# 18 groups of destinations through the dense pair table in six blocks of three, 124 nodes to a group, 105 units in front

**Profiler page.** How to read it: one execution, slowest core, us unless ns; L and a number is a source line. 1 busy time by engine, 2 the same in 40 slices (tenths; PEclk the granted TensorE clock), 3 DMA queues, 4 the chain that set the end, 5 groups by cost and what they waited for, 6 DMA issues and landing times.

```text
span 2439.9 us, 33760 instructions
## 1 busy us (share of the span) xinstructions
PE 1933.8 (79%) x10594; PEld 1445.7 (59%) x10595; DVE 895.9 (37%) x2673; ACT 395.6 (16%) x1060; POOL 1697.6 (70%) x1681
## 2 busy tenths in 40 slices
PE   1184954899888977767999999999964737999998
PEld 0072423555555666665666666666653626999997
DVE  7992200222122233423233333233246683333332
ACT  6201000000000001100000000000014563444443
POOL 1687777777777777765777777777758624666675
PEclk9997987999999998888999999999975558999999
DMA  9997323666566544445666666666572136888895
GB/s 327 328 324 255 127 61 90 183 178 183 177 180 177 169 121 135 136 114 171 184 187 184 185 181 185 184 182 187 156 224 81 60 107 167 208 214 207 212 212 126
DMA packets 263542, 431.40 MB, mean 177 GB/s; under 512 B 38800, under 2 KB 147023, under 8 KB 263279
## 3 DMA queue, kind: packets, MB, share of 16 engines
q1 hardware_dynamic: 180591, 253.79, 33.5%
q0 software_dynamic: 81088, 173.80, 27.5%
q10 hardware_dynamic: 1728, 2.13, 0.3%
HBM read 339.36 MB, written 91.16 MB: 176 GB/s over the span
## 4 chain that ended last, share of the span: by engine, by line
POOL 58%; issue 18%; PE 15%; DMA 5%; DVE 3%; SPq 1%; ACT 1%; POOLq 0%; DVEq 0%; ACTq 0%
POOL arena L571 44%; POOL pair_weights L556 10%; PE psum L1626 6%; PE psum L1634 6%; POOL ACC L587 2%; DMA out_dram<-ACC 2%; DMA pair_weights<-zeros 2%; POOL edge_cols L592 1%; PE psum L1617 1%; SPq L412 0%; PE psum L1575 0%; DVE ACC L1202 0%; DMA ACC<-rows_for_experts,ACC 0%; PE psum L1431 0%; DMA arena<-conv_rows,edge_cols 0%
## 5 line engine op out<-in xcount | busy, mean ns | idle before, releaser
L571 POOL DMA_INDIRECT arena<-conv_rows,edge_cols x1120 | 1066.1, 952 | 359.9 <-issue 359.9
L1507 PEld LDWEIGHTS psum<-arena 128*128 128x128 f32 x4480 | 593.3, 199 | 400.5 <-issue 329.9
L1507 PE MATMUL psum<-arena 128*128 128x128 f32 x4480 | 633.7, 287 | 215.6 <-DMA arena<-conv_rows,edge_cols 176.9
L1472 PE MATMUL psum<-arena,X 128*128 128x512 f32 x1568 | 736.1, 597 | 41.7 <-DMA arena<-pair_weights 32.7
L1472 PEld LDWEIGHTS psum<-arena,X 128*128 128x128 f32 x1568 | 274.7, 193 | 258.6 <-issue 225.7
L556 POOL DMA_INDIRECT pair_weights<-scale_b,mean_b x224 | 249.4, 1113 | 132.0 <-issue 68.0
L1105 DVE TENSOR_TENSOR ACC<-ACC,psum 128x256 f32 x80 | 33.8, 422 | 787.1 <-PE psum L1507 785.3
L1081 DVE TENSOR_SCALAR arena<-iota,edge_cols 128x128 f32<-128x128 f32 x1120 | 295.7, 361 | 6.1 <-issue 5.9
L637 POOL DMA_INDIRECT out_dram<-ACC x105 | 167.1, 1592 | 109.8 <-DMA out_dram<-ACC 77.0
L1626 PE MATMUL psum<-ACC,arena 128*128 128x128 f32 x1680 | 206.3, 276 | 0.2 <-DVE ACC L1320 0.2
L1634 PE MATMUL psum<-arena,ACC 128*128 x840 | 198.7, 380 | 0.7 <-ACT ACC L779 0.7
(11 more groups left out here) (282 smaller groups left out, 1351.4 us busy)
## 6 DMA issues: line engine op xcount, KB each, us to landing
arena<-pair_weights SPq DMA_DIRECT2D x329, 256.0 KB, 2.9
arena<-in_L_ffn_W_dram SPq DMA_DIRECT2D x113, 512.0 KB, 4.4
pair_weights<-zeros SPq DMA_DIRECT2D x4, 12544.0 KB, 83.0
arena<-conv_rows,edge_cols POOLq DMA_INDIRECT x1120, 3.1
arena<-pair_weights SPq DMA_DIRECT2D x9, 1792.0 KB, 7.7
conv_rows<-X SPq DMA_DIRECT2D x14, 896.0 KB, 6.0
X<-in_x_dram SPq DMA_DIRECT2D x12, 896.0 KB, 10.9
rows_for_experts<-ACC SPq DMA_DIRECT2D x7, 910.0 KB, 4.3
```

The costliest lines, as they stand in the source:

```text
L571: pool.indirect_dma_start(G[:, n * D:(n + 1) * D], None, y_tab[layer], bass.IndirectOffsetOnAxis(srcT[:, t:t + 1], 0)).then_inc(gathered[n ...
L1472: ins = m.matmul(bank(6 + c, BW), X[:, t * D + c * P:t * D + (c + 1) * P], table, start=(t == 0), stop=(t == NT - 1))
L1507: ins = m.matmul(bank(2 * (k % 2) + c, P), G[:, n * D + c * P:n * D + (c + 1) * P], S[:, n * P:(n + 1) * P], start=(j == 0), stop=(j == GT ...
```

**Starting point.**

| | before |
|---|---|
| median of 3 runs | 2447.93 us (2446.02 to 2448.87) |
| profiled execution | 2441.69 us, span 2439.9 us |
| PE busy | 1933.8 us (79%) |
| POOL busy | 1697.6 us (70%) |
| DVE busy | 895.9 us (37%) |
| ACT busy | 395.6 us (16%) |
| granted TensorE clock, mean | 0.918 |

**Reference program.**

```python
x = x + gnn(layernorm(x), [src, dst], edge_weight, ...)      # x: (6250, 256), src/dst: (100000,)

def gcn_conv(x, src, dst, w, W, b, n):
    xw = x @ W
    deg = segment_sum(w, dst, n)
    dinv = where(deg > 0, rsqrt(deg), 0.0)
    norm = dinv[src] * w * dinv[dst]
    return segment_sum(xw[src] * norm[:, None], dst, n) + b
...
out = relu(gcn_conv(x, ...)); out = gcn_conv(out, ...)       # two layers over the same edges
out = batchnorm(out); out = relu(out + identity)
...
# x = x + sum over the two best of 8 experts of weight * (gelu(xn @ W1 + b1) @ W2 + b2)
```

**Patch.** The dense table takes 18 groups in place of 16, in six blocks of three in place of four of four. A group's destinations take 124 columns in place of 128, so a unit is 128x372 in place of 128x512, and a layer has 6 x 49 = 294 units. 38 groups are gathered in place of 40, and 252 tiles are scattered in place of 224. In layer 0, 105 units run ahead in place of 63; then 8 units go to a group, in layer 1 25 units to 3 groups. The table is zeroed in pieces of 217 elements in place of 256. The table in DRAM grows from 4 x 49 x 128 x 512 to 6 x 49 x 128 x 372 cells.

```diff
--- before.py
+++ after.py
@@ -15,8 +15,10 @@
 GT = 14
 OH = 8
 WIN = 448
-DG = 16
-BG = 4
+DG = 18
+BG = 3
+WD = 124
+ZC = 217
 RW = 256
 HALO = 48
 MAXIN = 40
@@ -78,12 +80,12 @@
     NB = DG // BG
     DT = DG * GT
     DR = DT * P // RW
-    BW = BG * P
+    BW = BG * WD
     CELLS = NB * NP * BW
     UNITS = NB * NT
     PACE = GT * P * N // E
     GG = NG - DG
-    assert NG % (2 * DQ) == 0 and DQ * GT * P <= 2 * GT * D + 2 * GT * P + ASLOTS * BG * P
+    assert NG % (2 * DQ) == 0 and DQ * GT * P <= 2 * GT * D + 2 * GT * P + ASLOTS * BW
     RH = HALO + RW + HALO
     HW = RW // 2
     assert HW == P
@@ -120,8 +122,8 @@
         assert 11 * RW <= 2 * GT * P
         at += 2 * GT * P
         A_in = arena[:, at:at + ASLOTS * BW]
-        early_at = [A_in] + [G[:, h * GT * D:(h + 1) * GT * D] for h in range(2)]
-        assert GT * D == ASLOTS * BW
+        early_at = [A_in] + [G[:, h * GT * D:h * GT * D + ASLOTS * BW] for h in range(2)]
+        assert GT * D >= ASLOTS * BW
         rows_at = at + ASLOTS * BW
         src_h, dst_h, w_h, key_h = [arena[:, rows_at + n * RH:rows_at + (n + 1) * RH] for n in range(4)]
         src_h, dst_h = src_h.bitcast(I32), dst_h.bitcast(I32)
@@ -285,10 +287,10 @@
 
         LOADS = 9
         ROW_LOADS = 8
-        BEFORE = (63, 0)
+        BEFORE = (105, 0)
         assert BEFORE[0] % ASLOTS == 0 and NT % ASLOTS == 0 and (UNITS - BEFORE[0]) % ASLOTS == 0
         SETS = -(-NT // 4)
-        PER_GROUP = ((5, 1), (16, 3))
+        PER_GROUP = ((8, 1), (25, 3))
         TURN_LAG = 3
 
         def region(q):
@@ -420,8 +422,8 @@
 
                 sp.wait_ge(pads_set, 5)
                 for b in range(NB):
-                    sp.dma_start(pairs[b * NP * BW:(b + 1) * NP * BW, :].rearrange("(p r c) o -> p r (c o)", p=P, c=D),
-                                 zeros[:, :].unsqueeze(1).broadcast_to([P, NP * BW // (P * D), D])).then_inc(filled[b], 16)
+                    sp.dma_start(pairs[b * NP * BW:(b + 1) * NP * BW, :].rearrange("(p r c) o -> p r (c o)", p=P, c=ZC),
+                                 zeros[:, 0:ZC].unsqueeze(1).broadcast_to([P, NP * BW // (P * ZC), ZC])).then_inc(filled[b], 16)
                 sp.dma_start(rows_x[NP:NP + P, 0:D], zeros[:, :]).then_inc(spare_zeroed, 16)
                 sp.dma_start(rows_x[NP:NP + P, D:DX], zeros[:, 0:DX - D]).then_inc(spare_zeroed, 16)
 
@@ -530,7 +532,7 @@
                                 pattern=[[-1, P]], channel_multiplier=1)
                 g.affine_select(out=before[:, :], in_=before[:, :], compare_op=ALU.is_ge, fill=1.0, base=0,
                                 pattern=[[-1, P]], channel_multiplier=1)
-                g.iota(cell_at.rearrange("p (b k t) -> p b k t", b=NB, t=GT), [[NP * BW // P, NB], [1, BG], [0, GT]], base=0,
+                g.iota(cell_at.rearrange("p (b k t) -> p b k t", b=NB, t=GT), [[NP * BG, NB], [1, BG], [0, GT]], base=0,
                        channel_multiplier=0, allow_small_or_imprecise_dtypes=True)
                 g.iota(spare_at, [[P, DT]], base=0, channel_multiplier=1,
                        allow_small_or_imprecise_dtypes=True).then_inc(cells_at, 1)
@@ -833,7 +835,7 @@
 
                 v.tensor_reduce(bad[:, 0:1], dst_rel[:, 0:ET], AX_X, ALU.max)
                 chain(v.tensor_reduce(bad[:, 1:2], dst_rel[:, 0:ET], AX_X, ALU.min))
-                chain(v.tensor_scalar(bad[:, 2:3], bad[:, 0:1], float(P - 1), None, ALU.is_gt))
+                chain(v.tensor_scalar(bad[:, 2:3], bad[:, 0:1], float(WD - 1), None, ALU.is_gt))
                 chain(v.tensor_scalar(bad[:, 3:4], bad[:, 1:2], 0.0, bad[:, 2:3], ALU.is_lt, ALU.add))
 
 
@@ -902,7 +904,7 @@
                     cells = slice(h * DR, (h + 1) * DR)
                     chain(v.scalar_tensor_tensor(out=cell[:, cells], in0=by_half(bank(4, EC, 2)[:, 0:DT], h), scalar=float(BW),
                                                  in1=by_half(dst_rel[:, 0:DT], h), op0=ALU.mult, op1=ALU.add))
-                    chain(v.scalar_tensor_tensor(out=cell[:, cells], in0=by_half(cell_at, h), scalar=float(P),
+                    chain(v.scalar_tensor_tensor(out=cell[:, cells], in0=by_half(cell_at, h), scalar=float(WD),
                                                  in1=cell[:, cells], op0=ALU.mult, op1=ALU.add))
                     chain(v.scalar_tensor_tensor(out=hop[:, cells], in0=by_half(spare_at, h), scalar=float(CELLS),
                                                  in1=cell[:, cells], op0=ALU.add, op1=ALU.subtract))
@@ -1078,7 +1080,7 @@
                         def build(k):
                             for j in range(GT):
                                 n, t = k % 2 * GT + j, (DG + k) * GT + j
-                                v.tensor_scalar(S[:, n * P:(n + 1) * P], iota[:, 0:P], dst_rel[:, t:t + 1],
+                                v.tensor_scalar(S[:, n * P:n * P + WD], iota[:, 0:WD], dst_rel[:, t:t + 1],
                                                 wT[:, t:t + 1], ALU.is_equal, ALU.mult).then_inc(s_ready, 1)
 
                         def base_of(k):
@@ -1092,8 +1094,8 @@
                                     dve.wait_ge(dense_used, UNITS * layer + (b + 1) * NT)
                                 dve.wait_ge(added, GG * layer + so_far[0])
                                 dve.wait_ge(dense_added, n)
-                                a = acc[:, :, bass.ds(at, P)]
-                                v.tensor_tensor(a, a, psum[:, 6:8, k * P:(k + 1) * P], ALU.add).then_inc(dense_added, 1)
+                                a = acc[:, :, bass.ds(at, WD)]
+                                v.tensor_tensor(a, a, psum[:, 6:8, k * WD:(k + 1) * WD], ALU.add).then_inc(dense_added, 1)
                             so_far[1] += BG
 
                         def add_group(k):
@@ -1101,8 +1103,8 @@
                             dve.wait_ge(summed, GG * layer + k + 1)
                             dve.wait_ge(added, GG * layer + k)
                             dve.wait_ge(dense_added, DG * layer + so_far[1])
-                            a = acc[:, :, bass.ds(at, P)]
-                            v.tensor_tensor(a, a, psum[:, 2 * (k % 2):2 * (k % 2) + 2, 0:P], ALU.add).then_inc(added, 1)
+                            a = acc[:, :, bass.ds(at, WD)]
+                            v.tensor_tensor(a, a, psum[:, 2 * (k % 2):2 * (k % 2) + 2, 0:WD], ALU.add).then_inc(added, 1)
                             so_far[0] += 1
 
                         so_far = [0, 0]
@@ -1504,8 +1506,8 @@
                                 if j % 2 == 0:
                                     pe.wait_ge(gathered[n // 2], 32 * (GG // 2 * layer + k // 2 + 1))
                                 for c in range(KC):
-                                    ins = m.matmul(bank(2 * (k % 2) + c, P), G[:, n * D + c * P:n * D + (c + 1) * P],
-                                                   S[:, n * P:(n + 1) * P], start=(j == 0), stop=(j == GT - 1))
+                                    ins = m.matmul(bank(2 * (k % 2) + c, WD), G[:, n * D + c * P:n * D + (c + 1) * P],
+                                                   S[:, n * P:n * P + WD], start=(j == 0), stop=(j == GT - 1))
                                 if j == GT - 1:
                                     ins.then_inc(summed, 1)
                                 for d in range(units * j // GT, units * (j + 1) // GT):
```

**Effect.** The edit cost 3.6% of the run time.

| | before | changed |
|---|---|---|
| median | 2447.42 us (8 runs, 2446.02 to 2451.29) | 2538.45 us (8 runs, 2529.99 to 2540.21) |
| ratio | | 1.0364 (95% interval 1.035 to 1.0377) |
| span of the profiled execution | 2439.9 us | 2546.7 us |
| granted TensorE clock, mean | 0.918 | 0.892 |

The account below looks back on a forecast made before the run. GpSimd's issue of indirect DMAs was to set the pace, with TensorE becoming the bound in layer 1. About -4 us in layer 0 and -20 us in layer 1, less a microsecond or two, gave 2425 us (2406 to 2444).

Parts of the forecast that it names:

- the last term of my sum: Start of the kernel: the larger fill in smaller pieces makes the start slower by a microsecond or two.
- 4 us saved in layer 0: Layer 0, net of more scatters, an earlier first scatter and fewer gathers: about -4 us.
- the 105 units that now run ahead: Layer 0: they fit into the 51 us wait before the first gathered group and the later start of the gathers.
- The strongest way to the other side: Passes of 372 columns take 340 ns; layer 1 takes 718 us, scatters eat layer 0's gain: about 2463 us.
- 28 more scatters for +35 us: Layer 0, ahead of the gathers: 1.26 us each, 35 us more; an earlier first scatter may return some 4 us.
- Two groups less to gather in layer 0 for -35 us: Layer 0: 28 gathers fewer, -35 us; TensorE keeps up at 16.5 us against GpSimd's 17.6 us.
- Layer 1 for -20 us: Layer 1: TensorE becomes the bound at 17.9 us a group for 35.3 groups; net about -20 us.

Follow-up runs that it names:

- run 14: Not a label of a follow-up run: the words belong to one VectorE operation behind the gathers, executed 14 times on 128x896 tiles.

**Why the prediction was wrong.**

I predicted 2425 us (2406 to 2444) and got 2538.45 us, 3.6% slower than before where about 1% faster was forecast.

**The main cause.** The change zeroes its table in DRAM in pieces of 217 elements, 868 B to a packet, in place of 1024 B. In these pieces the DMA engines wrote 173 GB/s between 60 and 120 us, where they had written 329 GB/s before. The zeroing, and behind it on the same queue the store of X's rows and the early table loads, came about 200 us later (first early load issued at 405 us in place of 206 us). The early units on TensorE hold the buffer that the gathered rows need, so GpSimd, ready at 448 us, waited 98.2 us for them and began to gather at 546.1 us in place of 390.7. The scatters had ended late as well, 28.9 us later than with 1024 B pieces (last start 446.9 us and 418.0 us), since each block must be zeroed before it is scattered into. With nothing but the pieces put back to 1024 B the changed kernel took 2411.96 us, 0.9852 of the kernel before: 126 us of the changed kernel's time hang on the length chosen for a piece of zeros.

**Why 868 B is slow.** Not because it is short: pieces of 768 B, at multiples of 256 B, ran at 303 GB/s, and the kernel took 2412.88 us. Pieces of 992 B, all of them at multiples of 32 B and every second one at no multiple of 64 B, ran at 321 GB/s. Pieces of 1024 B that begin 4 B behind a multiple of 1024 B ran at 191 GB/s, with a kernel of 2502.41 us. Worked out from these rates with all 16 engines busy (16 times the length over the rate), a piece takes 50 ns at 1024 B on the grid (the grid: multiples of 32 B, counted from the start of the table), 41 ns at 768 B, 86 ns at 1024 B off the grid and 80 ns at 868 B. (The rates count all traffic of that stretch, of which the zeroing is nearly all.) Off the grid a piece of 1024 B costs 36 ns more on 50. Between the 41 ns and the 50 ns on the grid, a piece of 868 B would take some 45 ns by its length (an estimate), so its 80 ns are 36 ns more as well. That 868 B pieces are slow by their place is carried over from this, since no run wrote pieces of 868 B on the grid. What the memory or the engine does in that time the runs don't show. The kernel before, zeroed in 784 B pieces, ran at 245 GB/s, 51 ns a piece and only about 10 ns more than its length would give; each of these pieces has one of its two ends on the 32 B grid, and whether they lose less for that stays open.

The Trainium skill (Collectives: The Full Stack, Rules for kernel authors) has buffers of collectives 32-byte aligned, which it says prevents a read-modify-write in hardware. The traces of these plain DMAs agree on the grid: 321 GB/s on it, 191 GB/s off it; no run here shows whether a read-modify-write is the reason. The Trainium skill (DMA: Bandwidth & Descriptors, Specifications) also sets a line at a size: from 512 B up a transfer can go at the full rate, and below it a read-modify-write happens. The 868 B pieces are above that line, and the rate still fell to 173 GB/s, so the size alone doesn't decide.

**The step that failed** is the last term of my sum. To 4 us saved in layer 0 and 20 us in layer 1 it added "a microsecond or two for a start made slower by the larger fill in smaller pieces"; in the runs this start cost 126 us. I took the zeroing to go on at its rate of bytes, and looked only at how much there was of it. The kernel of before had shown that this was the stage to be careful with: from 100 to 200 us the DMA engines' share was 0.98, so whatever made the DMA slower there went straight into the start of the units. The second half of the miss is that I treated the end of the scatters (GpSimd) as the only way to the first gather. The other way goes by zeroing, store, early loads and early units; before the change TensorE stood idle for 51 us between its last early unit and the first gathered tile. The profile before showed that slack, but I spent it on the 105 units that now run ahead and never asked how late the first of them could start: it started at 417.8 us in place of 221.8, and with 992 B pieces at 241.2.

**The strongest way to the other side was the wrong one as well.** I named passes of 372 columns that don't shrink in proportion to their number of columns, for 2463 us. They did shrink: four took 1.25 us, 312 ns a pass against 310 ns forecast. (The starts that I scaled from, 1400.70 and 1402.42 us, give 430 ns for a pass of 512 columns and not the 427 that I wrote, so 312 ns for 372 columns as well.)

**The other steps, once the zeroing was out of the way** (the profiled execution with 992 B pieces, 2410.6 us, against 2439.9 us before):

- 28 more scatters for +35 us, of which some 4 us are given back by an earlier start: the first gather began at 420.0 us in place of 390.7, +29 us. The first scatter began at 65.6 us in place of 73.0, since block 0 is smaller, so 7 us were given back.
- Two groups less to gather in layer 0 for -35 us, with TensorE keeping up: 665 us in place of 701, -36 us.
- Layer 1 for -20 us, with TensorE as the slower engine: 675 us in place of 704, -28 us, so here the size was off and the limit too. TensorE and GpSimd came out level: a unit took 1.25 us where 1.24 was forecast, the tiles of a group, at 0.11 us a pass, 6.2 us in place of 6.5, so TensorE needed 17.7 us for a group and not 17.9, beside GpSimd's 17.6.
- Behind the gathers the kernel took 5 us more, which the sum had at nothing. In all it is 29 us less than before.

The idea of the change, fewer groups to gather for more units, was worth about 1.5%; the length chosen for the pieces of zeros cost about 5%.

**What to carry to other kernels.**

When a tile size changes, look at what it does to the addresses of every DMA piece in DRAM, the dullest transfers first: a range whose share for a partition isn't a multiple of 8 floats (here 18228) can't be cut into equal pieces that all lie on the 32 B grid, and here the cut into 217 floats about halved the rate of a stage that was bound by the DMA engines. Cutting the same range into aligned pieces and a small rest costs one more DMA. And in a sum, price each of the ways that lead to the event which sets the pace, and not only the one that was last before.

**What the runs showed of the hardware that I had not expected.**

- With the engines full, writes to DRAM in 1024 B pieces went at 324 to 329 GB/s on the grid and at 191 GB/s 4 B or 16 B off it. Both offsets gave the same rate, each in one run.
- The busy share that the profile gives for the DMA engines rose to 1.11 to 1.15 in the slow stretches (50 to 350 us), while the bytes fell to 152 to 177 GB/s in the changed kernel: the share tells that they are occupied, not how much they move. Nor is a share above 1 by itself a sign of slow writes: with 992 B pieces on the grid it was 1.09 from 50 to 100 us, at 326 GB/s.
- The spread of the changed kernels' times has a part that isn't theirs: behind the gathers one VectorE operation, run 14 times on 128x896 tiles, took 1526 ns, 2387 ns or 2984 ns in the mean, from run to run of the design with 18 groups. The stretch from the last gather to the end took 628 to 629 us, 633 to 635 us and 637 to 642 us with these (two profiles each; that of the changed kernel is among the slowest). What sets which of the three comes up the runs don't show.
